# Layer 0 of a two-layer transformer kernel: ternary scales and signs moved to VectorE, part of the key moves to GpSimd, projections planned in halves

## The chip, the cores and the metric

The program runs on all 8 cores of one Trainium2 chip. Four cores share one of the two batch rows; each core does the whole of layer 0 for its row of 1024 positions and a quarter of the positions of layer 1, and no core waits for another. The time is the device time in microseconds (us) of the slowest core; the time of a kernel is the median over runs. A profile is of one execution, and times inside it count from the start of that core's span.

## The reference

The input x is (2, 1024, 256). Layer 0, where the change lies, is (normalisation without weights, H = 16 heads of 16, HIDDEN = 682):

```python
x = x + attention(layernorm(x))        # q, k, v from wq, wk, wv; causal; softmax(q k / 4) v; then wo
x = x + ffn(layernorm(x))

def ternary_quant(w):                  # for each of w1, w3, w2
    s = mean(abs(w))
    return clip(round(w / s), -1, 1) * s

def ffn(x):
    return (silu(x @ w1q.T) * (x @ w3q.T)) @ w2q.T
```

A ternary weight is a sign (-1, 0 or 1: w against s/2 and -s/2) times one scale s for the whole matrix. Layer 1 is a grouped-query attention with rotary and positional terms and a mixture of low-rank experts; the change does not touch it.

## The kernel before

**Stages.** `layer0_attention` (from line 309) is one block in which every engine has its own list of instructions; the next block, `ternary_ffn`, begins when all engines have ended theirs. The signs of w1, w3, w2 (128x1536 each, tiles that the trace calls `queries` and `keys_la`) and the three scales must be ready by then.

**The attention.** Queries and keys are projected for four heads (a quad) and one half of the 1024 positions at a time, values for two blocks of 128 positions at a time: 12 projections, 8 of them for queries and keys. Each has four banks of PSUM in turn (`proj_bank`, bank 4 + n % 4). ScalarE copies a bank as its high part (`evacuate`, lines 619 to 628), VectorE subtracts that from the bank for the low part (`split`, line 528), and a value projection is only copied. Then DMAs between tiles of SBUF spread the 16 rows of every head to where the score matmuls want them (`move`, line 453): 12 DMAs for the queries or the keys of one quad, 8 of the high part and 4 of the low part. For quad 0 each half is moved by itself (12 DMAs a half), for the others both halves at once.

**Units.** A unit is one quad with one half of the queries: (0, 0), (0, 1), (1, 0), ... (3, 1), unit 0 to 7. For each, TensorE first does all scores for the row maxima (items `max`, line 698: queries times keys, with masks by line 706), VectorE reduces them (line 533) and ends the unit's maxima with one small reduction (`neg_max`, line 539). TensorE turns it (item `turn`, line 738), VectorE splits it (lines 547 and 550), and four small DMAs write it as two more rows of the queries (`put_max`, line 462). Then come the couples (scores again, with the maxima subtracted in the matmul), the exponentials on ScalarE (line 639), the mixes (probabilities times values, line 795, all in bank 7, called OUT), and after the last mix of a unit `copy_out` (line 651), the item `out` (line 743) and its division (lines 557 and 564). Four items `pair` apply wo, with residual and row statistics on VectorE (lines 584 and 61).

**The order.** `merge` (line 150) is a planner that runs while the kernel is built. It keeps an estimated time for TensorE, VectorE and ScalarE, with costs written into it, and at every step takes the entry that can start first: a projection, an item, a couple, a mix. All engines then walk the same ORDER, each doing its part of every entry, so the order is fixed on each engine. `loaded(u)` is the estimated time at which the moves of unit u's queries and keys are there; couples start only after all projections. Where TensorE would wait for more than `BUSY + HOP`, in the stretch before the first couple or after the last mix, an entry `busy` puts in matmuls of ones with ones that nobody reads (`keep_busy`, line 803), each fp32 128x128. Before the planned part 40 such matmuls warm the engine up.

**What the change touches.** VectorE sums the magnitudes of the raw weights (`sum_magnitudes`, line 570) right after projections 0 (two of them) and 3 (one). Three items `scale` on TensorE (line 747) add them over the partitions, and `take_scale` (lines 575 to 578) makes s, s/2 and -s/2; in the planner no maximum comes before all three. GpSimd then makes the signs with three instructions for each matrix (lines 513 to 517); it does nothing else after that until the next block. The raw weights are loaded by SyncE (SP, line 480) ahead of the moves. The DMAs of SP and of ScalarE's queue stand in their lists like instructions: a wait in front of one holds up all behind it. ScalarE issues the key moves of quad 0 (`SPREAD`, line 431), in pieces behind its evacuations; SP issues everything else. GpSimd issues no DMA.

Of the kernel before, what the change touches and what calls it, by code (L numbers as in the profile page):

```python
# [4 lines left out]
FP32 = mybir.dt.float32  # L5
FP32R = mybir.dt.float32r
BF16 = mybir.dt.bfloat16
ALU = mybir.AluOpType
# [4 lines left out]
BATCH, SEQ, DM = 2, 1024, 256  # L13
# [136 lines left out]
def merge(units, maxes, couples, groups, group_of, projections):  # L150
# [3 lines left out]
    HOP, MAX_LAG, BUSY = 200.0, 4300.0, 280.0  # L154
# [5 lines left out]
    next_max, next_couple, next_mix, next_project, items = [0, 0], 0, 0, 0, 0  # L160
    turns, outs = [], []
    tail = [("pair", j) for j in range(4)]
    scales = [("scale", n) for n in range(3)]
# [3 lines left out]
    loaded = lambda u: (12500.0, 20000.0, 37000.0, 37000.0, 55000.0)[u] if u < 5 else 0.0  # L167
# [24 lines left out]

    while True:
        choices = []
        if next_project < projections:
            start = max(pe, evacuated[next_project - 4] if next_project >= 4 else 0.0)
            choices.append((start, 3, "project", None))
        at = slot_free[items % 2]
        now = max(pe, at)
        u, i = next_max  # L200
        pending = [(max(now, neg_at[t]), 0, ("turn", t)) for t in turns] + [(max(now, out_at[o]), 1, ("out", o)) for o in outs]
        if scales:
            pending.append((max(now, 12000.0), 0, scales[0]))
        elif 0 in turns:
# [3 lines left out]
        elif not turns:  # L208
            pending += [(max(now, ready_tail(entry)), 3, entry) for entry in tail if ready_tail(entry) is not None][:1]
# [19 lines left out]
        if not choices:  # L229
            return order, taken  # L230
        start, _, kind, what = min(choices, key=lambda c: (c[0], c[1]))
        if next_project == projections and (next_couple == 0 or next_mix == len(groups)) and start - pe > BUSY + HOP:
            order.append(("busy", int((start - pe - HOP) / BUSY)))
        if kind == "project":
            order.append(("project", next_project))
            if next_project in (0, 3):
                order += [("sum", n) for n in ((0, 1) if next_project == 0 else (2,))]
            pe = start + 1860.0
            act = max(act, pe + HOP) + 600.0
            evacuated.append(act + 900.0)  # L240
            next_project += 1
        elif kind == "couple":
            cu, kb, pair, per, q0 = couples[what]
# [69 lines left out]
def layer0_attention(nc, rows, next_rows, x_dram, ident, tables_dram, psum, weights_dram, wo0, wo_sb, ternary, scales):  # L313
# [11 lines left out]
    with ExitStack() as ctx:  # L325
# [46 lines left out]
        MOVES = 16 * QUAD * 6  # L372

# [41 lines left out]
        ORDER, BANKS = merge(UNITS, MAXES, COUPLES, GROUPS, group_of, NP)  # L415
# [15 lines left out]
        SPREAD = {0: [(0, 0, (0, 1))], 1: [(0, 0, (2, 3))], 2: [(0, 1, range(QUAD))], 3: [(1, 0, (0,))], 4: [(1, 0, (1,))],  # L431
# [1603 lines left out]
```

## Time and profile before

| | us |
|---|---|
| median of 3 runs | 414.24 (412.28 to 416.78) |
| the profiled execution | 415.74 |
| its span, core 0 (the slowest) | 413.9 |
| spans of the eight cores | 407.9 to 413.9 |
| busy in core 0's span: TensorE, VectorE, ScalarE, GpSimd | 378.8, 290.7, 217.2, 130.3 |

The span runs from the first to the last instruction of a core; 1.84 us of the execution lie around it. The layer-0 attention takes the first 199.6 us of it. Rows name engines PE (TensorE), PEld (its weight loads), DVE (VectorE), ACT (ScalarE), POOL (GpSimd) and SP (SyncE); a q behind a name is the engine's queue, where DMAs are issued. PEclk is the granted clock of TensorE, as a share of the full one (1.00 is 2.4 GHz, 0.50 is 1.2 GHz).

### The profile page before, as it was taken

What the parts mean: (1) busy time and instruction counts of PE and PEld (TensorE: products, weight loads), DVE (VectorE), ACT (ScalarE), POOL (GpSimd) and SP (SyncE); (2) the same over time, 40 slices, a digit from 0 to 9 for tenths busy, and PEclk for the clock granted to TensorE, in tenths of its full rate; (3) what the DMA queues carried; (4) which work ended last, traced back from release to release, by engine and by line L of the source; (5) the groups of instructions that cost most, each with busy time, mean ns of one, the idle gap of its engine ahead of it and who ended that gap; (6) DMA issues with size and microseconds to landing.
All of it is one profiled execution on the core that took longest, in us unless ns stands there. A gap on an engine that the chain in (4) does not pass through costs nothing. (4 is left out here: it accounts for less than half of the span.)

```text
span 413.9 us, 7146 instructions; the slowest of 8 cores (407.9 to 413.9 us)
## 1 busy us (share of the span) xinstructions
PE 378.8 (92%) x2642; PEld 237.7 (57%) x2642; DVE 290.7 (70%) x495; ACT 217.2 (52%) x369; POOL 130.3 (31%) x112
## 2 busy tenths in 40 slices
PE   8989899899999999899899899399899999999986
PEld 8754444444544544446688677366466565565575
DVE  3535866747788788114757688539999999997863
ACT  1321232355676677885366647276465465678421
POOL 0008995000000000000167003137564564587300
PEclk9996855558999999999999999799999999999999
DMA  6745230340143000000490046604543944631010
GB/s 202 247 109 120 40 64 2 63 80 16 26 75 58 5 2 2 4 2 2 137 352 23 0 108 153 170 17 107 126 103 89 250 100 103 160 89 38 25 52 25
DMA packets 21741, 34.62 MB, mean 84 GB/s; under 512 B 5128, under 2 KB 12296, under 8 KB 21580
## 3 DMA queue, kind: packets, MB, share of 16 engines
q1 hardware_dynamic: 20908, 33.38, 31.7%
q10 hardware_dynamic: 800, 0.80, 0.8%
q8 instruction: 21, 0.34, 0.3%
q14 instruction: 12, 0.10, 0.1%
HBM read 14.96 MB, written 0.72 MB: 38 GB/s over the span
## 5 line engine op out<-in xcount | busy, mean ns | idle before, releaser
L639 ACT ACTIVATE a_probs<-psum 128x512 f32<-128x512 f32 (+2 forms) x160 | 78.9, 561 | 52.7 <-PE psum L706 29.5
L533 DVE TENSOR_REDUCE a_part_max<-psum 128x2 f32<-128x1024 f32 (+2 forms) x80 | 86.5, 1115 | 23.7 <-PE psum L706 11.8
L1320 ACT ACTIVATE arena<-psum 128x896 f32<-128x896 f32 (+4 forms) x48 | 38.9, 811 | 47.8 <-PE psum L1589 47.2
L1286 POOL TENSOR_TENSOR arena<-arena,keep_sb 128x128 f32<-128x128 f32 x64 | 51.2, 818 | 30.3 <-ACT arena L1342 30.3
L1410 DVE TENSOR_TENSOR arena<-arena 128x896 f32<-128x896 f32 (+6 forms) x52 | 48.2, 927 | 3.5 <-PE psum L1610 1.2
L698 PE MATMUL psum<-a_q,a_k 50*128 50x512 f32 (+3 forms) x192 | 43.4, 467 | 4.8 <-ACT a_probs L639 3.0
L795 PE MATMUL psum<-a_probs,a_values 128*17 128x512 f32 (+3 forms) x384 | 45.6, 553 | 1.0 <-ACT a_out_sb L651 1.0
L698 PE MATMUL psum<-a_k,a_q 48*128 48x512 f32 (+3 forms) x192 | 44.6, 490 | 1.9 <-DVEq L552 0.8
L1962 POOL CAST keys_hh<-arena 112x1024 fp32r<-112x1024 f32 x1 | 1.0, 1038 | 137.7 <-DMA arena<-key_aux 137.7
L1588 PE MATMUL psum<-queries,keys_hh 128*128 128x512 f32 (+4 forms) x96 | 37.0, 390 | 7.1 <-DMA queries<-a_q_low 6.3
L698 PEld LDWEIGHTS psum<-a_q,a_k 50*128 50x128 f32 x192 | 20.9, 206 | 38.9 <-ACT a_probs L639 35.7
L1610 PE MATMUL psum<-arena,a_values 128*64 128x512 f32 (+7 forms) x256 | 41.1, 424 | 1.1 <-POOL arena L1286 1.0
L1342 ACT ACTIVATE arena<-arena 128x896 f32<-128x896 f32 (+4 forms) x48 | 40.1, 838 | 0.0
L1276 POOL TENSOR_TENSOR a_swapped<-a_swapped,sin 128x512 f32<-128x512 f32 x16 | 20.5, 1285 | 54.4 <-DVE a_swapped L1361 54.4
L1588 PEld LDWEIGHTS psum<-queries,keys_hh 128*128 128x128 f32 x96 | 18.5, 193 | 24.9 <-issue 20.4
L1589 PE MATMUL psum<-queries,keys_la 128*128 128x512 f32 (+4 forms) x96 | 32.7, 350 | 0.0
L698 PEld LDWEIGHTS psum<-a_k,a_q 48*128 48x128 f32 x192 | 23.0, 232 | 12.7 <-issue 5.6
L1610 PEld LDWEIGHTS psum<-arena,a_values 128*64 128x64 f32 x256 | 13.7, 135 | 14.7 <-issue 8.0
L977 PE MATMUL psum<-xh,queries 128*128 128x512 f32 x48 | 19.2, 400 | 1.9 <-PEq L437 1.2
L1589 PEld LDWEIGHTS psum<-queries,keys_la 128*128 128x128 f32 x96 | 18.7, 195 | 1.4
L977 PE MATMUL psum<-xl,queries 128*128 128x512 f32 x48 | 18.9, 394 | 0.0
L826 PE MATMUL psum<-a_probs 128*128 128x512 f32 x32 | 17.4, 671 | 0.6 <-ACT a_probs L115 0.6
(191 smaller groups left out, 676.5 us busy)
## 6 DMA issues: line engine op xcount, KB each, us to landing
keys_hh<-a_k_high SPq DMA_DIRECT2D x26, 128.0 KB, 2.4
queries<-a_q_high SPq DMA_DIRECT2D x26, 128.0 KB, 2.3
a_raw<-w SPq DMA_DIRECT2D x3, 768.0 KB, 10.1
arena<-wq SPq DMA_DIRECT2D x1, 2048.0 KB, 13.2
a_wo<-wo SPq DMA_DIRECT2D x8, 256.0 KB, 2.8
queries<-a_q_low SPq DMA_DIRECT2D x13, 128.0 KB, 2.4
keys_la<-a_k_low SPq DMA_DIRECT2D x12, 128.0 KB, 2.4
rows<-x SPq DMA_DIRECT2D x4, 256.0 KB, 6.4
```

The source lines that it names most:

```text
L533: nc.vector.reduce_max(part_max[:, u % 2, s, :, pair:pair + per, qb], scores, AXIS.X).then_inc(free, 1)
L639: nc.scalar.activation(to[:, pair:pair + per, par, :], score_bank(c, par, per * (512 - q0)).rearrange("k (b n) -> k b n", b=per), ACT.Exp, ...
L698: last = nc.tensor.matmul(to[par], first, second, start=True, stop=mask is None)
L795: last = nc.tensor.matmul(psum[32 * h:32 * h + HD0 + 1, OUT, q0:512], values[:, kb, QUAD * UNITS[u][0] + h, :], probs[:, g % GROUP_SLOTS, ...
L977: last = nc.tensor.matmul(psum[:, UP[w] + c % 2, :], signs[w][:, k, c * P:c * P + P], part[:, k, i * 512:i * 512 + 512], start=(m == 0), s ...
L1286: nc.gpsimd.tensor_tensor(part, part, keep[:, :].unsqueeze(1).broadcast_to([P, REP, OB]), ALU.mult).then_inc(masks_done, 1)
L1320: nc.scalar.activation(to, scores, ACT.Tanh, scale=1.0 / (30.0 * HD1 ** 0.5)).then_inc(tanhs_done, 1)
L1342: nc.scalar.activation(chunk(s), chunk(s), ACT.Exp, scale=30.0).then_inc(exps_done, 1)
L1410: nc.vector.tensor_tensor(to, to, of, ALU.add).then_inc(adds_done, 1)
L1588: nc.tensor.matmul(to, hh[:, cols], mine[:, 0], start=True, stop=False)
L1589: last = nc.tensor.matmul(to, la[:, cols], mine[:, 1], start=False, stop=True)
L1610: last = nc.tensor.matmul(out[:, :, OB * kb:OWN], values[:, kb, HD1 * g:HD1 * g + HD1], prob(s, kb)[:, :, a, :], start=(kb == 0), stop=(kb ...
```

## The change

- The three sums, the scales and the signs now all stand behind the last unit's maxima. One item `scale` does all three scales. The signs are made by VectorE in two instructions for each matrix, where the planner sees VectorE free; GpSimd's nine instructions are gone.
- The raw weights are loaded by SP behind unit 1's `put_max`.
- The keys of (quad 0, half 1) and of quad 1 are moved by DMAs that GpSimd issues. SP's moves of quad 1's queries stand behind its half of unit 0's `put_max`. ScalarE keeps only the key moves of (quad 0, half 0).
- A query or key projection is planned as two halves; its split is an entry of its own. While unit 0's maxima are open, a projection is put off by up to `PATIENCE`.
- `busy` entries stand wherever TensorE would wait for more than `BUSY + HOP / 2`, up to the first mix, in bank 4 before the first couple and in bank 7 after it; there are none behind the last mix.

```diff
 def merge(...):
-    HOP, MAX_LAG, BUSY = 200.0, 4300.0, 280.0
+    HOP, MAX_LAG, BUSY, PATIENCE = 200.0, 4300.0, 280.0, 500.0
-    scales = [("scale", n) for n in range(3)]
+    scales, signs = [("scale",)], [0, 1, 2]
-    loaded = lambda u: (12500.0, 20000.0, 37000.0, 37000.0, 55000.0)[u] if u < 5 else 0.0
+    loaded = lambda u: (13500.0, 23500.0, 36000.0, 36000.0, 55000.0)[u] if u < 5 else 0.0
+    def split_next():
+        ready, n = splits.pop(0)
+        order.append(("split", n))
+        dve = max(dve, ready) + 690.0
+        evacuated[n] = dve + HOP
...
+        while splits and splits[0][0] <= pe:
+            split_next()
         if next_project < projections:
             start = max(pe, evacuated[next_project - 4] if next_project >= 4 else 0.0)
-            choices.append((start, 3, "project", None))
+            choices.append((start + PATIENCE * (u == 0 and pe > loaded(0)), 3, "project", None))
...
-        if scales:
-            pending.append((max(now, 12000.0), 0, scales[0]))
-        elif 0 in turns:
+        if u > last_unit and not turns and not summed:
+            order += [("sum", n) for n in range(3)]
+            dve = max(dve, pe) + 3 * 1750.0
+            summed.append(dve + HOP)
+        if summed and scales:
+            pending.append((max(now, summed[0]), 0, scales[0]))
+        if signs and not scales and dve <= pe:
+            order.append(("signs", signs.pop(0)))
+            dve = max(dve, pe) + 3400.0
+        if 0 in turns:
             pass
...
-        elif not turns:
+        elif not turns and not scales:
             pending += [(max(now, ready_tail(entry)), 3, entry) for entry in tail if ready_tail(entry) is not None][:1]
...
-        if next_project == projections and (next_couple == 0 or next_mix == len(groups)) and start - pe > BUSY + HOP:
-            order.append(("busy", int((start - pe - HOP) / BUSY)))
+        if next_mix == 0 and next_project == projections and start - pe > BUSY + HOP / 2:
+            order.append(("busy", int((start - pe - HOP / 2) / BUSY), 4 if next_couple == 0 else 7))
         if kind == "project":
-            order.append(("project", next_project))
-            if next_project in (0, 3):
-                order += [("sum", n) for n in ((0, 1) if next_project == 0 else (2,))]
-            pe = start + 1860.0
+            start -= PATIENCE * (u == 0 and pe > loaded(0))
+            order.append(("project", next_project, half))
+            pe = start + (1860.0 if whole(next_project) else 930.0)
...
-        SPREAD = {0: [(0, 0, (0, 1))], 1: [(0, 0, (2, 3))], 2: [(0, 1, range(QUAD))], 3: [(1, 0, (0,))], 4: [(1, 0, (1,))],
-                  5: [(1, 0, (2,))], 6: [(1, 0, (3,))], 7: [(1, 1, (0, 1))], 8: [(1, 1, (2, 3))]}
+        SPREAD = {0: [(0, 0, (0, 1))], 1: [(0, 0, (2, 3))], 2: [(0, 1, range(QUAD))]}
...
             def _(sp):
-                for n in range(3):
-                    sp.dma_start(raw[n][:, :], ternary[n][0].rearrange("p a b -> p (a b)")).then_inc(raw_in[n], 16)
...
+                put_max(sp, 0, (1,))
                 move_quad(1, Q)
-                put_max(sp, 0, (1,))
-                move_quad(1, K)
                 for u in range(1, NU):
                     put_max(sp, u)
+                    if u == 1:
+                        for n in range(3):
+                            sp.dma_start(raw[n][:, :], ternary[n][0].rearrange("p a b -> p (a b)")).then_inc(raw_in[n], 16)
                     if u < 5:
                         move_quad(2 + (u - 1) // 2, (Q, K)[(u - 1) % 2])
...
             def _(pool):
-                    nc.gpsimd.tensor_scalar(signs, raw[n][:, :], half_scale[:, n:n + 1], None, ALU.is_gt).then_inc(sign_steps, 1)
-                    nc.gpsimd.tensor_scalar(raw[n][:, :], raw[n][:, :], minus_half[:, n:n + 1], None, ALU.is_lt)\
-                        .then_inc(sign_steps, 1)
-                    nc.gpsimd.tensor_tensor(signs, signs, raw[n][:, :], ALU.subtract).then_inc(signs_done, 1)
+                for part in range(2):
+                    move(pool, 0, (1,), K, part, moved_to=pool_moved[0])
+                for part in range(2):
+                    move(pool, 1, (0, 1), K, part, moved_to=pool_moved[1])
...
             def _(dve):
+                def take_signs(n):
+                    signs = ternary[n][1]
+                    dve.wait_ge(scaled, 3)
+                    nc.vector.tensor_scalar(signs, raw[n][:, :], minus_half[:, n:n + 1], None, ALU.is_lt).then_inc(sign_steps, 1)
+                    dve.wait_ge(sign_steps, n + 1)
+                    nc.vector.scalar_tensor_tensor(signs, raw[n][:, :], half_scale[:, n:n + 1], signs.bitcast(FP32), ALU.is_gt, ALU.subtract)\
+                        .then_inc(signs_done, 1)
...
             def _(pe):
                         if i == 0:
-                            pe.wait_ge(moved_of(quad, half), MOVES)
+                            if (quad, half) in pool_moves:
+                                pe.wait_ge(moved_of(quad, half), MOVES // 2)
+                                pe.wait_ge(pool_moved[pool_moves[quad, half]], MOVES // 2)
+                            else:
+                                pe.wait_ge(moved_of(quad, half), MOVES)
...
-                        pe.wait_ge(summed, of + 1)
-                        last = nc.tensor.matmul(bank[:, 0, 0:1], ones[:, :], sums[:, of:of + 1], start=True, stop=True)
+                        pe.wait_ge(summed, 3)
+                        last = nc.tensor.matmul(bank[:, 0, 0:3], ones[:, :], sums[:, :], start=True, stop=True)
...
-                        for k in range(KC):
+                        for k in halves:
                             last = nc.tensor.matmul(bank, weights[QK][:, k, quad * P:quad * P + P], xt[:, k, own_cols(at)],
                                                     start=(k == 0), stop=(k == KC - 1))
-                    last.then_inc(product, 1)
+                    if KC - 1 in halves:
+                        last.then_inc(product, 1)
```

## Rows read from the trace of the kernel before

**Rows 1.** The page's slices of the span, each 10.35 us: TensorE's granted clock.

```profile
PEclk9996855558999999999999999799999999999999
```

**Rows 2.** The cores' view: span and mean granted clock.

```profile
core 6: 407.9 us, clock 0.950
```

**Rows 3.** Stretches of core 0: length, engines' busy us (instructions), granted clock, DMA share, GB/s.

```profile
46.00:48.00 2.00, 0.85 (x5) 0.43 (x5) 1.44 (x5) 0.51 (x1) 2.00 (x1) 1.00 0.00 0
48.00:50.00 2.00, 1.87 (x17) 1.35 (x18) 2.00 (x2) 0.32 (x1) 2.00 (x2) 0.68 0.03 6
167.20:191.40 24.20, 23.08 (x221) 11.75 (x218) 4.81 (x15) 18.21 (x39) 0.00 (x0) 1.00 0.01 2
```

**Rows 4.** Two stretches of core 6, the same columns (PE, PEld, DVE, ACT, POOL).

```profile
52.00:54.00 2.00, 1.53 (x16) 0.92 (x16) 2.00 (x3) 1.46 (x3) 1.92 (x2) 0.78 0.61 105
80.00:82.00 2.00, 1.96 (x26) 1.02 (x22) 1.36 (x2) 1.49 (x3) 0.00 (x0) 0.90 0.27 51
```

**Rows 5.** TensorE in order of time, core 0: start, us, what [idle before <-releaser].

```profile
31.94 0.59 PE L747 MATMUL psum<-a_sums,a_ones 128*128 128x1 f32 x2 [2.66 <-DVEq L579]
32.45 0.48 PE L698 MATMUL psum<-a_k,a_q 48*128 48x128 f32 x2
...
46.51 0.50 PE L698 MATMUL psum<-a_k,a_q 48*128 48x512 f32 x2
...
189.95 0.71 PE L803 MATMUL psum<-a_ones 128*128 128x128 f32 x4
...
194.81 3.62 PE L766 MATMUL psum<-own,a_kh 128*128 128x256 f32 x16
```

**Rows 6.** VectorE in order of time, core 0: a split, the ends of units' maxima.

```profile
31.06 0.69 DVE L528 TENSOR_TENSOR a_kl<-psum,a_kh 128x512 fp32r<-128x512 f32 x1 [2.31 <-ACT a_kh L627]
...
45.99 0.17 DVE L539 TENSOR_REDUCE a_neg_max<-a_part_max 128x16 f32<-128x16 f32 x1
70.82 0.19 DVE L539 TENSOR_REDUCE a_neg_max<-a_part_max 128x16 f32<-128x32 f32 x1
...
145.61 0.17 DVE L539 TENSOR_REDUCE a_neg_max<-a_part_max 128x16 f32<-128x16 f32 x1
165.29 0.19 DVE L539 TENSOR_REDUCE a_neg_max<-a_part_max 128x16 f32<-128x32 f32 x1
```

**Rows 7.** ScalarE and its queue in order of time, core 0.

```profile
19.50 3.66 ACTq L453 DMA_DIRECT2D a_k<-a_kh  x4
...
23.23 2.49 ACTq L453 DMA_DIRECT2D a_k<-a_kl  x4
25.77 0.60 ACT L627 ACTIVATE a_kh<-psum 128x512 fp32r<-128x512 f32 x1 [1.97 <-PE psum L821]
...
30.43 0.60 ACT L627 ACTIVATE a_kh<-psum 128x512 fp32r<-128x512 f32 x1 [0.68 <-issue]
```

**Rows 8.** Issues of line 453 from 15 to 40 us: length on SP, landing times.

```profile
L453 SPq DMA_DIRECT2D a_q<-a_kl x9: 587/591/627, 22.3 to 40.0; - x9
...
DMA to landing us min/median/max: 1.9/2.6/5.0
```

**Rows 9.** Stretches of core 0 for line 533 alone: length, VectorE busy (instructions), clock.

```profile
33.40:46.00 12.60, 6.07 (x6) 0.80 0.45 100
```

**Rows 10.** Core 6 in order of time: unit 1's first maxima, ends of units 1 and 7.

```profile
45.33 0.51 PE L698 MATMUL psum<-a_k,a_q 48*128 48x512 f32 x2
...
67.45 0.19 DVE L539 TENSOR_REDUCE a_neg_max<-a_part_max 128x16 f32<-128x32 f32 x1
...
157.13 0.19 DVE L539 TENSOR_REDUCE a_neg_max<-a_part_max 128x16 f32<-128x32 f32 x1
```

**Rows 11.** SP's queue in order of time, core 0: raw weights, quad 2's keys.

```profile
8.03 5.61 SPq L480 DMA_DIRECT2D a_raw<-w  x3
...
90.97 2.49 SPq L453 DMA_DIRECT2D a_k<-xl  x4
```

**Rows 12.** VectorE's line 570: ns min/median/max, first and last start.

```profile
L570 DVE TENSOR_REDUCE a_sums<-a_raw x3: 1742/1753/1754, 18.2 to 27.0; 128x1 f32<-128x1536 f32 x3
```

More of the change, by code:

```diff
@@ L147, in three_pass, with merge @@
     return last
-def merge(units, maxes, couples, groups, group_of, projections):
+def merge(units, maxes, couples, groups, group_of, projections, whole):
     PE_COLUMN, MIX_COLUMN, DVE_COLUMN, ACT_COLUMN = 0.62, 1.75, 1.07, 0.75
-    HOP, MAX_LAG, BUSY = 200.0, 4300.0, 280.0
+    HOP, MAX_LAG, BUSY, PATIENCE = 200.0, 4300.0, 280.0, 500.0
     order = []
@@ L372, in layer0_attention @@
         MOVES = 16 * QUAD * 6
+        pool_moved = [sem(f"pool_moved{n}") for n in range(2)]
+        pool_moves = {(0, 1): 0, (1, 0): 1, (1, 1): 1}
         def max_parts(half):
@@ L437, in layer0_attention, with move @@
         with nc.Block() as block:
-            def move(issuer, quad, halves, which, part, heads=range(QUAD)):
+            def move(issuer, quad, halves, which, part, heads=range(QUAD), moved_to=None):
                 nth = max(part_nth[quad, half] for half in halves)
@@ L601, in _ @@
                 for kind, *rest in ORDER:
-                    if kind == "project":
+                    if kind == "split":
                         split(*rest)
@@ L605, in _ @@
                         sum_magnitudes(*rest)
+                    elif kind == "signs":
+                        take_signs(*rest)
                     elif kind == "item":
@@ L659, in _ @@
                     if kind == "project":
-                        evacuate(*rest)
+                        if rest[1] == 0 and rest[0] not in value_items:
+                            continue
+                        evacuate(rest[0])
                         if rest[0] == 0:
@@ L719, in wait_banks, with item @@
                             pe.wait_ge(free, nth + 1)
-                def item(n, kind, of, i=None):
+                def item(n, kind, of=None, i=None):
                     bank = slot(n)
@@ L840, in _ @@
                     if kind == "project":
-                        if rest[0] > 0:
-                            project(*rest)
+                        n, half = rest
+                        if n > 0:
+                            project(n, range(KC) if n in value_items else (half,))
                     elif kind == "item":
```

50 lines of the change are left out of this document (30 added, 20 removed).

## The prediction

> **What bounds the kernel now.** I read the slices first: full clock but for slices 3 to 9 (counted from 0) and one in layer 1, and half clock in slices 5 to 8, some 52 to 93 us [rows 1]. The cores' view next: core 0 takes 413.9 us, core 6 407.9 at a higher mean clock, with the same program [rows 2]. So where the clock falls is worth some 6 us, and the landmarks to compare are the ends of the units' maxima. Core 0 ends unit 1 at 70.82 and unit 7 at 165.29, 94.5 us [rows 6]; core 6 at 67.45 and 157.13, 89.7 us [rows 10], which is 29.9 us for two units. Core 6 is back at full clock at about 80 us [rows 4], so half clock up to there costs nothing behind unit 1. The stages behind the attention are not touched and keep their time.
>
> Then the order of time around the start. TensorE has projected eight of twelve by 29.3 us and idles 2.66 us in front of a scale item; the first maximum runs at 32.45 [rows 5]. The chain into it: VectorE reads the scales only behind a split that waits for ScalarE, that waits for an evacuation at 30.43 marked "issue", that is, ScalarE was issuing key moves [rows 6, 7]. The maxima themselves don't need the scales. Half clock follows. Later TensorE is busy for only 0.85 us of 46 to 48, and the clock is at half from 48 to 50 on [rows 3]; core 6 falls at 52 to 54, busy 1.53 of 2 us [rows 4].
>
> **The change part by part.**
>
> *Unit 0's maxima.* They need the moves of (quad 0, half 0). ScalarE's last four stay as they are, issued from 23.23 to 25.72 [rows 7], landing 2.6 us later [rows 8]: 28.3. From there VectorE has six reductions, 6.07 us [rows 9], two splits at 0.69 and the small reduction, 0.17 [rows 6], behind some 0.6 us of the first matmuls: 28.3 + 0.6 + 6.07 + 1.38 + 0.17 = 36.5, against 45.99. The half projections fill TensorE's waits in between, 0.9 us each instead of 1.9, so that a maximum waits less for one. If the landing takes its longest, 5.0 us [rows 8], this is 38.9 and still ahead of what follows.
>
> *What is late next: GpSimd's key moves.* Unit 1's maxima need the keys of (quad 0, half 1). GpSimd can start behind the evacuation that ends at 25.77 + 0.60 = 26.4 [rows 7], and GpSimd is free, since its nine sign instructions are gone. No row shows a DMA issued by GpSimd. Bounds for one issue: SP's 0.59 us for the same kind of move [rows 8], and 5.61 / 3 = 1.87, SP's costliest issue, of the raw weights [rows 11]. I take 0.9, by the nearest row, four key moves on ScalarE in 3.66 us [rows 7]. Twelve issues and a landing: 26.4 + 10.8 + 2.6 = 39.8. The ends of the range are 36.1 and 51.4. Before, unit 1's first maximum stood at 46.51 [rows 5], so 6.7 of the 9.5 us survive this step. The next twelve (keys of quad 1) land 10.8 us later, at 50.6, and SP's queries of quad 1, now behind unit 0's `put_max`, issue from some 40 us for 12 x 0.59 = 7.1 and land at 50; unit 2 wants both only at the end of unit 1, past 60. VectorE's write over the old keys waits for GpSimd's moves too, and is later still.
>
> *Unit 1's maxima* take from first matmul to last reduction 24.3 us on core 0 [rows 5, 6], 22.1 on core 6 [rows 10], and at full clock, for unit 7 with unit 6's couples beside it, 19.7 from end to end [rows 6]. One more split falls into them than before: 0.7. Which of the three applies depends on the clock. For it: the fillers now stand in every gap up to the first mix, and dense half projections stand among the first maxima. Against it: between the first mix and unit 1's couples there is nothing that fills, VectorE alone needs some 16 us there, and that stretch was at half clock on both cores. I take core 6's: 39.8 + 22.1 + 0.7 = 62.6, a gain of 8.2 us over 70.82.
>
> *Units 2 to 7* at core 6's pace: 89.7 for 94.5, a gain of 4.8. This holds if the clock is back within 13 us of unit 1's end, as on core 6 (67.45 to about 80).
>
> *The raw weights on SP* stand behind unit 1's `put_max`, with 5.61 us of issue [rows 11] ahead of quad 2's queries, unit 2's `put_max` and quad 2's keys. The keys' last issue ended at 93.46 [rows 11], 22.6 us behind unit 1's end; with 5.6 more and 2.6 for landing this is 30.8, and two units at full pace take 29.9: up to 0.9 us of wait once at unit 4. I take 0.5. Unit 2's `put_max` is 5.6 us later as well, but its couples come behind all those of unit 1. That the loads no longer stand in front of the first moves can only help; I take nothing for it.
>
> *VectorE in the tail.* From 167.2 to 191.4 it is busy 4.81 of 24.2 us [rows 3]: 19.4 us free. It gets three sums at 1.75 [rows 12], 5.25; three scale steps, 0.45; and six sign instructions over the same 1536 columns, at 1.75 like the sum, or for the one with two inputs 3 x 0.69 = 2.07 like the split [rows 6], 10.5 to 11.5. That is 16.2 to 17.2, so it fits with 2 to 3 us left, because TensorE, 23.08 of 24.2 us busy there, covers it. If the last pair of instructions stands in front of the last `out`, the end is late by up to 3.8. Between 0 and 3.8 I take 0.5.
>
> *The fillers behind the last mix go.* Ten matmuls of ones, two groups of which the first is shown, bridged TensorE's waits near 190 and 191 [rows 5]. Without them the stretch looks like 46 to 48 us. If the clock falls, the last 3.62 us of matmuls [rows 5] take up to twice as long; 0 to 3.6, I take 0.5.
>
> *Sum.* 413.9 - 8.2 - 4.8 + 0.5 + 1.0 = 402.4 us of span. The profiled execution took 1.84 us beside its span and was 1.5 above the median of the three runs, so 402.4 + 1.84 - 1.5 = 402.7 us. About 1% is what a measurement of this kernel can tell from no change.
>
> **The rivals.**
>
> *The clock holds throughout.* Then unit 1 ends at 39.8 + 19.7 + 0.7 = 60.2, and the span is 413.9 - 10.6 - 4.8 + 1.5 = 400.0, time 400.3. For it: from 103 us on the slices of core 0 hold full clock through the same kind of unit [rows 1]. Against it: the unfilled stretch behind the first mix, and eight cores, of which the slowest counts.
>
> *Half clock for as long as on core 0.* Unit 1 ends at 39.8 + 24.3 + 0.7 = 64.8, nothing is gained behind it, and SP's queue has time: 413.9 - 6.0 + 1.0 = 408.9, time 409.2. For it: the slowest core was of this kind. Against it: the fall at 48 followed a gap that is now filled.
>
> *Slower: GpSimd's issues take long.* At 1.87 us for each, unit 1's first maximum stands at 51.4. TensorE takes its list in order, so remaining projections and couples stand behind it, the clock falls as it did behind the 2.66 us, and unit 1 ends at 51.4 + 24.3 = 75.7: 413.9 + 4.9 + 1.0 = 419.8, time 420.1. It decides from 26.4 + 12 x + 2.6 = 46.5, x = 1.46 us. For it: nothing in the trace shows that GpSimd issues as fast as SP. Against it: 1.46 is over twice the median of the other two queues. The Trainium skill, "SBUF — State Buffer", section "SBUF: two separate sides", warns that a DMA issued by GpSimd starves while VectorE runs an instruction that takes both of its SBUF ports. By its example of about 3.1 us instead of 0.62, twelve issues would take 37 us, and by an estimate from that page the time would be near 435. No row here has such a pair; what VectorE runs there, reductions and splits, reads PSUM [rows 6].
>
> *The gain is given back in the tail.* Half clock as on core 0, with the tail at 3.8 + 3.6 instead of 1.0: 409.2 + 6.4 = 415.6. Against it are the 2 to 3 us left on VectorE.
>
> **How the numbers follow.** Forecast 0.42, clock holds 0.23, half clock as on core 0 0.17, tail 0.10, GpSimd slow 0.08. Low end: the clock holds, GpSimd issues at 0.59 (then VectorE's 36.5 and the turn set the start, about 1.5 earlier) and the tail costs nothing, 400.3 - 2.5, about 397.5. High end: half clock as on core 0 with 3 us more in the tail, 412. This leaves out GpSimd slow and most of the tail case. Faster by over 1% (below 410.1): 0.42 + 0.23 + 0.12 of the 0.17 = 0.77; within 1%: the other 0.05 and the tail, 0.15; slower: 0.08.
>
> **What would show it.** In the profile of the changed kernel: the first maximum near 28.3 and no wait of 2 us ahead of it; unit 0's maxima ended near 36.5; unit 1's first maximum near 39.8 on a GpSimd DMA; unit 1 ended near 62.6 and unit 7 some 90 us later; the twelve GpSimd issues 0.9 us each; half clock ended within 13 us of unit 1's end on every core; no wait on the last `out` behind a sign instruction. It is wrong if unit 1's first maximum stands later than 46.5, if the half clock on the slowest core lasts past 90 us, or if VectorE is still at the signs when the last `out` is there.

## The result and the profile after

The changed kernel takes 408.24 us (median of 4 runs, 407.54 to 412.12) beside 414.23 us (412.28 to 416.78) for the kernel before on the same chip; the ratio is 0.989, with a 95% interval of 0.984 to 0.994. It is faster, by 1.1%, where 2.8% was forecast. Runs in which one die was disturbed are left out of this ratio and of those below.

The profiled execution took 408.21 us. First lines of its page, with the granted clock by slices (each is 406.4 / 40 = 10.2 us) and GpSimd's own queue of DMAs:

```profile
span 406.4 us, 7125 instructions; the slowest of 8 cores (403.2 to 406.4 us)
...
PEclk9999985799999997798999999699999999999999
...
q0 software_dynamic: 768, 1.18, 1.3%
```

Half clock fills slices 5 to 8 in [rows 1]; here it is parts of slices 5 to 7, some 58 to 76 us, and the clock falls again in slices 15, 16 and 18, which were at full clock before. The timeline of TensorE on core 0, as in [rows 5] (start, duration, line, out<-in, in brackets the idle time ahead and what ended it):

```profile
29.00 0.33 PE L735 MATMUL psum<-a_k,a_q 48*128 48x128 f32 x2
...
38.81 0.27 PE L779 MATMUL psum<-ident,a_neg_max 128*16 128x128 f32 x1
39.01 0.50 PE L735 MATMUL psum<-a_k,a_q 48*128 48x512 f32 x2
...
57.55 0.27 PE L779 MATMUL psum<-ident,a_neg_max 128*16 128x128 f32 x1 [0.78 <-DVE a_neg_max L563]
...
60.80 0.69 PE L735 MATMUL psum<-a_k,a_q 48*128 48x384 f32 x2 [0.76 <-DVE a_part_max L557]
...
152.42 0.28 PE L779 MATMUL psum<-ident,a_neg_max 128*16 128x128 f32 x1
...
157.24 1.22 PE L735 MATMUL psum<-a_q,a_k 50*128 50x512 f32 x4 [2.31 <-DMA a_q<-a_max_low]
...
180.35 0.63 PE L784 MATMUL psum<-ident,a_out_sb 128*128 128x128 f32 x4 [0.81 <-ACT a_out_sb L686]
182.54 1.14 PE L795 MATMUL psum<-ident,a_kl 128*128 128x128 f32 x8 [1.56 <-DVE a_kl L588]
...
185.71 4.16 PE L807 MATMUL psum<-own,a_kh 128*128 128x256 f32 x16
191.12 0.47 PE L1021 MATMUL psum<-xh,queries 128*128 128x512 f32 x1 [1.25 <-PEq L465]
```

The first maximum runs at 29.00 without a wait (32.45 behind 2.66 us of idling in [rows 5]); unit 1's first maximum follows unit 0's turn at once, at 39.01 (46.51). Then look at the last turn, at 152.42, and at the waits behind it. VectorE on the same core, as in [rows 6]:

```profile
37.28 0.17 DVE L563 TENSOR_REDUCE a_neg_max<-a_part_max 128x16 f32<-128x16 f32 x1
...
57.22 0.19 DVE L563 TENSOR_REDUCE a_neg_max<-a_part_max 128x16 f32<-128x32 f32 x1
...
148.17 0.19 DVE L563 TENSOR_REDUCE a_neg_max<-a_part_max 128x16 f32<-128x32 f32 x1
...
152.73 0.28 DVE L571 CAST a_max_high<-psum 16x128 fp32r<-16x128 f32 x1 [3.12 <-PE psum L779]
...
153.48 5.07 DVE L594 TENSOR_REDUCE a_sums<-a_raw 128x1 f32<-128x1536 f32 x3 [0.15 <-DVE a_max_low L574]
...
178.90 1.01 DVE L620 TENSOR_SCALAR keys_la<-a_raw,a_minus_half 128x1536 fp32r<-128x1536 f32 x1
179.94 1.82 DVE L622 SCALAR_TENSOR_TENSOR keys_la<-a_raw,a_half_scale,keys_la 128x1536 fp32r<-128x1536 f32 x1
181.68 0.25 DVE L581 RECIPROCAL a_recip<-psum 128x16 f32<-128x16 f32 x1
```

Unit 1 ends at 57.22 (70.82 before), unit 7 at 148.17 (165.29). Core 0's span falls from 413.9 to 405.7, and the landmarks say where:

| stretch, core 0 | before | after | difference | forecast |
|---|---|---|---|---|
| start to unit 1's end | 70.8 | 57.2 | -13.6 | -8.2 |
| to unit 7's end | 94.5 | 91.0 | -3.5 | -4.3 |
| to the first feed-forward matmul | 34.4 | 43.0 | +8.6 | +1.0 |
| the rest | 214.2 | 214.6 | +0.4 | 0 |

All eight cores show the third row: 34.4 to 36.0 us before, 40.1 to 43.9 after. This stretch, from unit 7's end to the first feed-forward matmul, is called the tail below. So over 17 us were gained and half of that was given back in the tail. On core 0, 24.7 us from unit 7's end to the last mix became 31.4, and 9.7 from there to the feed-forward became 11.6.

The reason for the first of these stands in the order that the planner writes out. From the last maximum of unit 7 on, TensorE's list is (a mix or couple as unit and block of keys, turn and out by unit):

```
before:  mix 5.7, couples 6.0 and 6.1, turn(7), mix 6.0, couples 6.2 and 6.3, mix 6.1, out(5)
after:   mix 5.7, couple 6.0, out(5), couples 6.1, mix 6.0, couples 6.2 and 6.3, mix 6.1, turn(7)
```

The planner's own estimates show why. Maxima take two pairs of PSUM banks in turn, 0 and 1 or 2 and 3, and behind the last maximum an `out` may only go to bank 0 while couples are left. Before the change three scale items stood ahead of all maxima. The last maximum then fell on banks 0 and 1, so that the last turn and out(5) were both estimated to start when it was done, and the planner's rank put the turn first. Without the three it falls on banks 2 and 3, bank 0 is free earlier, and out(5) gets in ahead by 0.6 us of the planner's own estimate. The turn then stands behind everything that could still run: 152.42 - 148.17 = 4.25 us behind the small reduction. In the kernel before it came 1.0 us behind the one at 165.29 [rows 6]:

```profile
166.29 0.28 PE L738 MATMUL psum<-ident,a_neg_max 128*16 128x128 f32 x1
```

The row maxima land late, TensorE idles 2.31 us at 157.24 in front of unit 7's couples, and the clock is at half from 156 to 166.

### The profile page after: what moved, and what is told of

Same layout as the page of the kernel before. It is cut to its first block and busy times, and to the rows that moved or that the text cites. A ratio compares the mean times of both kernels' runs of the same rounds, so it can differ in the third digit from the quotient of the medians.

```text
span 406.4 us, 7125 instructions; the slowest of 8 cores (403.2 to 406.4 us)
## 1 busy us (share of the span) xinstructions
PE 370.1 (91%) x2634; PEld 233.4 (57%) x2634; DVE 297.4 (73%) x495; ACT 217.5 (54%) x369; POOL 105.8 (26%) x127
## 3 DMA queue, kind: packets, MB, share of 16 engines
q1 hardware_dynamic: 20524, 32.59, 31.9%
## 5 line engine op out<-in xcount | busy, mean ns | idle before, releaser
L557 DVE TENSOR_REDUCE a_part_max<-psum 128x2 f32<-128x1024 f32 (+2 forms) x80 | 86.1, 1114 | 15.1 <-PE psum L743 10.2
L1330 POOL TENSOR_TENSOR arena<-arena,keep_sb 128x128 f32<-128x128 f32 x64 | 50.3, 804 | 30.3 <-ACT arena L1386 30.3
L735 PE MATMUL psum<-a_q,a_k 50*128 50x512 f32 (+3 forms) x192 | 42.1, 452 | 5.4 <-DMA a_q<-a_max_low 2.4
L836 PE MATMUL psum<-a_probs,a_values 128*17 128x512 f32 (+3 forms) x384 | 43.3, 526 | 1.0 <-ACT a_out_sb L686 1.0
L735 PEld LDWEIGHTS psum<-a_q,a_k 50*128 50x128 f32 x192 | 20.0, 195 | 40.1 <-ACT a_probs L674 34.6
L1632 PE MATMUL psum<-queries,keys_hh 128*128 128x512 f32 (+4 forms) x96 | 36.9, 390 | 6.7 <-DMA queries<-a_q_low 5.9
L735 PE MATMUL psum<-a_k,a_q 48*128 48x512 f32 (+3 forms) x192 | 39.2, 433 | 1.5 <-DVE a_part_max L557 1.2
L1386 ACT ACTIVATE arena<-arena 128x896 f32<-128x896 f32 (+4 forms) x48 | 40.1, 838 | 0.0
L735 PEld LDWEIGHTS psum<-a_k,a_q 48*128 48x128 f32 x192 | 20.0, 196 | 12.6 <-DVE a_part_max L557 5.3
L867 PE MATMUL psum<-a_probs 128*128 128x512 f32 x32 | 15.6, 611 | 0.6 <-ACT a_probs L115 0.6
```

The source lines that it names most:

```text
L557: nc.vector.reduce_max(part_max[:, u % 2, s, :, pair:pair + per, qb], scores, AXIS.X).then_inc(free, 1)
L735: last = nc.tensor.matmul(to[par], first, second, start=True, stop=mask is None)
L836: last = nc.tensor.matmul(psum[32 * h:32 * h + HD0 + 1, OUT, q0:512], values[:, kb, QUAD * UNITS[u][0] + h, :], probs[:, g % GROUP_SLOTS, ...
L1330: nc.gpsimd.tensor_tensor(part, part, keep[:, :].unsqueeze(1).broadcast_to([P, REP, OB]), ALU.mult).then_inc(masks_done, 1)
L1386: nc.scalar.activation(chunk(s), chunk(s), ACT.Exp, scale=30.0).then_inc(exps_done, 1)
L1632: nc.tensor.matmul(to, hh[:, cols], mine[:, 0], start=True, stop=False)
```

## The experiments

Theory A: the flipped order explains the tail. Theory B: VectorE's new load does. Theory C: the fillers missing behind the last mix do. The first four runs tell these apart; the others take the gain at the start into its parts. Middle of the eight cores (least to most), from one profile each, in us:

| kernel | unit 0's end | unit 1's end | unit 7's end | unit 7's end to last mix | last mix to feed-forward |
|---|---|---|---|---|---|
| before | 45.6 (44.6 to 47.8) | 69.7 (67.4 to 70.8) | 161.6 (157.1 to 165.3) | 24.8 | 9.7 |
| after | 37.1 (36.1 to 37.9) | 57.0 (56.0 to 57.8) | 148.0 (146.0 to 149.4) | 31.0 | 11.6 |
| e1_turn_first | 36.8 | 56.8 | 148.7 (146.7 to 149.0) | 26.5 | 13.0 |
| e2_small_signs | 40.9 | 60.8 | 151.7 | 30.3 | 9.7 |
| e3_tail_fill | 36.8 | 56.7 | 147.6 | 31.1 | 10.4 |
| e4_turn_fill | 36.9 | 56.8 | 148.6 | 26.5 | 13.1 |
| e5_signs_early | 37.2 | 57.1 | 148.8 | 26.2 | 13.5 |
| e6_no_gpsimd | 36.9 (36.3 to 37.7) | 58.0 (56.8 to 58.9) | 149.4 | 30.9 | 11.5 |
| e7_whole | 37.6 (37.3 to 38.6) | 57.3 (57.0 to 58.3) | 146.6 (146.2 to 148.0) | 30.2 | 11.2 |
| e8_old_fill | 36.5 (36.2 to 37.6) | 60.3 (59.6 to 61.4) | 154.0 (149.7 to 156.1) | 31.2 | 11.7 |
| e9_ternary_early | 39.0 (37.6 to 43.0) | 68.2 (63.9 to 71.1) | 159.2 (154.0 to 165.6) | 24.8 | 9.7 |
| e10_best | 38.0 | 57.7 | 147.1 (146.7 to 149.3) | 26.8 | 9.7 |
| e11_gap_fill | 37.9 | 57.6 | 146.8 (143.9 to 152.9) | 26.9 | 9.7 |
| e12_ternary_only | 39.1 (38.2 to 40.8) | 61.5 (58.4 to 63.1) | 153.9 (150.0 to 154.6) | 30.1 | 10.2 |
| e13_raw_later | 37.9 | 57.6 | 145.0 (144.3 to 148.9) | 26.9 | 9.7 |

**The last turn first.**

```diff
- ... [(max(now, out_at[o]), 1, ("out", o)) for o in outs]
+ ... [(max(now, out_at[o]), 1, ("out", o)) for o in outs if last_unit not in turns]
```

> The changed kernel with one edit in the planner: the last unit's turn comes ahead of unit 5's out, as in the kernel before. Counted from the end of unit 7's maxima to the second row normalisation of line 93 behind it, the kernel before took 36.9 us (core 0), the changed one 46.5 (core 7). Theory A, the order: TensorE ran dry for 2.3 us because the turn of unit 7 stood some 4 us late, and the clock fell for 10 us; this run takes 39 to 40 us there, has no half clock between 155 and 170 us, and a time near 402. Theory B, VectorE's load: the three sums and the signs hold the tail up; this run gains 1 us at most, time 407 to 408. Theory C, the fillers missing behind the last mix, is open to both: some 2 us are left at the end of the attention in this run.

The ratio to the kernel before is 0.976 (0.969 to 0.983), and 4.5 of the 6.2 us ahead of the last mix come back: the turn is at 150.35, and unit 7's couples no longer wait for the row maxima. Of the 1.7 us that stay, most goes with the clock: cores 2 and 4, at full clock there, take 25.4 us, the five cores with 3.4 us of half clock 26.5, and the one with 6.8 us 28.1. The time, 405.1 to 405.8 us, is not the 402 of theory A: the end gets worse, 13.0 us. TensorE and VectorE on core 0:

```profile
150.35 0.38 PE L779 MATMUL psum<-ident,a_neg_max 128*16 128x128 f32 x1
...
175.95 0.63 PE L784 MATMUL psum<-ident,a_out_sb 128*128 128x128 f32 x4 [0.81 <-ACT a_out_sb L686]
179.59 1.41 PE L795 MATMUL psum<-ident,a_kl 128*128 128x128 f32 x8 [3.01 <-DVE a_kl L588]
```

```profile
175.95 1.01 DVE L620 TENSOR_SCALAR keys_la<-a_raw,a_minus_half 128x1536 fp32r<-128x1536 f32 x1
177.00 1.82 DVE L622 SCALAR_TENSOR_TENSOR keys_la<-a_raw,a_half_scale,keys_la 128x1536 fp32r<-128x1536 f32 x1
178.73 0.25 DVE L581 RECIPROCAL a_recip<-psum 128x16 f32<-128x16 f32 x1
```

The last out's transpose ends at 176.58, and its reciprocal starts at 178.73, straight behind the signs of the third matrix. The clock is at half from 180 to 184.

**The signs small, and fillers at the end.** In e2 the sums and signs take 12 of the 1536 columns; GpSimd sets the signs to ones in its first instructions, which delays the start by some 4 us, so only stretches are compared.

```diff
- nc.vector.tensor_reduce(sums[:, n:n + 1], raw[n][:, :], ...
+ nc.vector.tensor_reduce(sums[:, n:n + 1], raw[n][:, 0:12], ...
- nc.vector.tensor_scalar(signs, raw[n][:, :], minus_half...
+ nc.vector.tensor_scalar(signs[:, 0:12], raw[n][:, 0:12], minus_half...
```

> The changed kernel in the same order, but the sums and sign instructions of VectorE work on 12 of the 1536 columns, so that nearly all their time is gone; the other columns of the signs are set to one by GpSimd early, so the scales and the signs are not those of the weights. Theory A: the wait of 2.3 us ahead of unit 7's couples and the half clock behind it stay, and the stretch from the end of unit 7's maxima to the second normalisation stays at 45 to 46.5 us. Theory B: it falls to 40 us or less. The last out no longer waits behind a sign instruction: 0.7 us.

Ahead of the last mix hardly anything comes back (30.3 us of 31.0), behind it all does (9.7). So B holds for the end alone, worth 1.9 us. In e3 fillers stand behind the last mix again, in bank 6; in e4 the same on top of e1.

```diff
- if next_mix == 0 and next_project == projections and ...
+ if next_mix in (0, len(groups)) and next_project == projections and ...
```

> The changed kernel with matmuls of ones behind the last mix again, in bank 6. Theory C: the fall of the clock at about 184 us goes and the stretch from the last mix's end to the first matmul of the next block falls from 11.6 us to 9.7; the time falls by 2 us, the half clock at 157 to 167 us stays. Theories A and B: no more than that 2 us.

> Both edits, the turn of unit 7 first and matmuls of ones behind the last mix. Theories A and C together: 37 to 38 us from the end of unit 7's maxima to the second normalisation, as in the kernel before with its lighter VectorE, and a time of 399 to 401. Theory B: 405 or more.

The fillers gain 1.2 us of the 1.9 behind the last mix in e3, whose single run (409.2 us) is no faster all the same. In e4 they gain nothing, with 0.982 (0.976 to 0.988) and 406.4 to 409.1 us, where theory B had 405 or more: behind two groups of six matmuls TensorE still waits 2.4 us on core 0, and the clock falls near 180 us on the other seven cores. C is at most a follower of B.

**The signs earlier.** e1 with the signs allowed onto VectorE 1.5 us sooner:

```diff
- if signs and not scales and dve <= pe:
+ if signs and not scales and dve <= pe + 1500.0:
```

> The order of e1_turn_first, and the sign matrices put into VectorE's order as soon as the estimate has VectorE no more than 1.5 us behind TensorE, so that signs 2 stand before the second pair's copy and not directly ahead of the last output division. Theory B at the end (the two sign instructions of matrix 2, 1.0 and 1.82 us, stand ahead of the last reciprocal and keep the last pair 3 us from TensorE, whose clock then halves): the stretch from the last mix to the first feed-forward matmul falls from 12.9 us (e1) to 9.6 to 10.5, no half clock near 180 us, ratio to before about 0.970. Rival (the last division waits for its own transpose, or the clock falls at 180 us for lack of matmuls anyway): that stretch stays within 0.5 us of 12.9 and the ratio within 0.003 of e1's 0.976. Second rival (the signs, put earlier, hold back the mask or the pair copies in units 6 and 7): from unit 7's end to the last mix grows from 26.5 us by as much as the end gains.

A miss: 13.5 us, ratio 0.979 (0.972 to 0.986). That is about what the first rival had, but not for its reasons: TensorE's wait is still there, and the reciprocal waits neither for its own transpose, which ends at 177.60, nor for the clock, but behind other work on VectorE (core 0):

```profile
177.00 0.60 PE L784 MATMUL psum<-ident,a_out_sb 128*128 128x128 f32 x4
180.25 1.27 PE L795 MATMUL psum<-ident,a_kl 128*128 128x128 f32 x8 [2.65 <-DVE a_kl L588]
```

```profile
177.28 0.69 DVE L608 TENSOR_TENSOR rows<-psum,rows 128x512 f32<-128x512 f32 x1 [2.56 <-PE psum L807]
178.12 0.75 DVE L61 BATCH_NORM_STATS2 stats<-rows 128x6 f32<-128x256 f32 x2
178.90 0.38 DVE L68 BATCH_NORM_AGGREGATE mean_var<-stats 128x2 f32<-128x6 f32 x4
179.32 0.17 DVE L71 TENSOR_SCALAR var_eps<-mean_var 128x4 f32<-128x4 f32 x1
179.40 0.25 DVE L581 RECIPROCAL a_recip<-psum 128x16 f32<-128x16 f32 x1
```

With the signs out of the way, the planner had put the second pair's product right in front of the last out, and the statistics of its rows, 2.1 us, now stand where the signs stood. What must be ahead of time is everything on VectorE in front of that reciprocal.

**The parts of the start.** e6 gives GpSimd's key moves back to ScalarE and SP, e7 plans every projection whole, e8 takes the old filler rule; each is the changed kernel otherwise.

```diff
- pool_moves = {(0, 1): 0, (1, 0): 1, (1, 1): 1}
+ pool_moves = {}
```

> The changed kernel with its 24 GpSimd key moves given back: group 0's to ScalarE's spread queue and SyncE's, group 1's spread over ScalarE's items and the rest on SyncE, as before the change; sums, scales and signs stay on VectorE, halves stay. Theory (the GpSimd moves clear ScalarE and SyncE in the first unit, half of the gain of units 0 and 1): unit 0's end 3 to 6 us later than the changed kernel's 35.9 to 37.6, unit 1's end 6 to 10 us later than its 55.8 to 57.5. Rival (the scale work that left ScalarE and the halved projections are the whole gain, and the moves lie in gaps): both unit ends within 1.5 us of the changed kernel's. The tail (unit 7's end to the first feed-forward matmul) stays at 42 to 44 us in either case, as the order of its work is the same.

```diff
- pe = start + (1860.0 if whole(next_project) else 930.0)
+ pe = start + 1860.0
```

> The changed kernel with every projection planned whole again, not in halves. Theory (halves let a score couple in between two halves of a projection, worth 1 to 3 us in unit 0 and nothing behind it): unit 0's end 1 to 3 us later than 35.9 to 37.6, unit 1's end moved by the same, later distances between unit ends unchanged within 1 us, the tail 42 to 44 us. Rival (the halves are what brings unit 0's nine microseconds): unit 0's end 5 us or more later. Second rival (the halves do nothing): all unit ends within 0.7 us.

```diff
- if next_mix == 0 and next_project == projections and start - pe > BUSY + HOP / 2:
+ if next_couple == 0 and next_project == projections and start - pe > BUSY + HOP:
```

> The changed kernel with the filler rule of before: filler matmuls only ahead of the first score couple, and only in longer gaps. Theory (the new fillers keep TensorE's clock up between unit 0's couples and its first mix, so that the clock falls at 58 us and not at 48): the clock falls between 40 and 52 us, and units 1 to 3 end 2 to 8 us later than the changed kernel's (55.8 to 57.5, 63.8 to 66.3, 86.0 to 89.4). Rival (the clock is kept by the earlier work itself): fall at 57 to 62 us, unit ends within 1 us. The tail stays at 42 to 44 us in either case.

e6: the theory fell and its rival held, GpSimd's moves do nothing for unit 0 and 1.0 us for unit 1. e7: no theory had it. Without the halves unit 0 ends 0.4 us later, but unit 3 and all behind it 1.4 us earlier. The halves seem to lose that time: unit 3 ends 31.1 to 31.9 us behind unit 1 (middle core) in the changed kernel and e1 to e6, which all have halves, and 29.4 and 29.9 behind it in e7 and e10, which have not. The half clock in that stretch lasts 10.2 us on six cores of e7 and 13.6 or more on seven of the changed kernel. e8 went by its theory. Windows of core 0, the changed kernel first and then e8 (columns: window, its length, busy time of TensorE, its weight loads, VectorE, ScalarE, GpSimd, granted clock, DMA share, GB/s):

```profile
44.00:46.00 2.00, 1.77 (x22) 1.50 (x20) 2.00 (x3) 1.28 (x1) 0.00 (x0) 1.00 0.31 56
46.00:48.00 2.00, 2.00 (x20) 1.38 (x20) 2.00 (x3) 1.20 (x3) 0.00 (x0) 1.00 0.55 95
48.00:50.00 2.00, 2.00 (x24) 1.11 (x23) 2.00 (x3) 1.79 (x4) 0.00 (x0) 1.00 0.55 100
```

```profile
44.00:46.00 2.00, 1.52 (x18) 1.19 (x18) 2.00 (x3) 1.20 (x1) 0.00 (x0) 1.00 0.57 103
46.00:48.00 2.00, 1.64 (x16) 0.96 (x14) 2.00 (x3) 1.29 (x3) 0.00 (x0) 0.82 0.59 105
48.00:50.00 2.00, 2.00 (x18) 1.14 (x22) 1.91 (x2) 1.49 (x4) 0.00 (x0) 0.50 0.54 100
```

Sixteen filler matmuls by the trace's count (eight in e8) keep TensorE busy here and the clock up; without the other eight it falls at 46 to 49 us on every core instead of 58 to 61. That is worth 3.3 us at unit 1's end and 5.9 at unit 7's; the single run of e8 took 417.5 us.

**The ternary work.** e9 is e6 with the sums, scales and signs back in their old places; e12 is the kernel before with this part of the change alone.

```diff
+ if scales:
+     pending.append((max(now, 12000.0), 0, scales[0]))
...
+ if next_project in (0, 3) and half == 0:
+     order += [("sum", n) for n in ((0, 1) if next_project == 0 else (2,))]
```

> The kernel of e6_no_gpsimd with the ternary work put back where it was before the change: raw weights loaded ahead of the first moves, sums behind projections 0 and 3, three scale items ahead of the first maximum, signs by GpSimd. Halved projections, the later splits, the planner's new constants and the new filler rule stay. Theory (the scale items ahead of the maxima are what held unit 0, neither GpSimd's moves nor the halves): unit 0 ends at 43 to 47 us as in the kernel before, instead of 36 to 38, and unit 1 at 64 to 70. Rival (the new projection order and constants brought it): unit 0 ends by 39.5. For the tail, theory (the flipped order of the last turn comes from the number of scale items ahead of it): the order written out has the last turn ahead of out(5) again, and with no ternary work there unit 7's end to the first feed-forward matmul is 34 to 37 us; rival (the tail is longer for lack of fillers behind the last mix): 40 us or more.

> The kernel before with one part of the change alone: the sums, scales and signs behind the last unit's maxima, on VectorE, the raw weights loaded behind unit 1's row maxima; ScalarE and SyncE keep all key moves, projections stay whole, fillers as before. Theory (this part brings the gain at the start and also the loss in the tail, since its one scale item in the place of three turns round the order of the last turn and out(5)): unit 0 ends at 36 to 40 us, unit 1 at 57 to 63, the clock falls between 44 and 52 us as in e8_old_fill, the tail is 41 to 44 us, time 404 to 413, ratio 0.975 to 0.997. Rival (the parts only work together): unit 0 ends after 42 us, and with the longer tail the time is above that of the kernel before, ratio over 1.005.

In e9 unit 0 ends at 39.0, as the rival had it, but unit 1 at 68.2, as the theory had it, 10.2 us behind e6; the last turn is first again and the tail is back at 34.5 us, with no fillers behind the last mix. The time, 416.0 us, is that of the kernel before (415.9 on that chip). In e12 the start gains 6.5 us at unit 0 and 8.2 at unit 1, the order of the last turn is flipped, the tail is 40.3 us, and nothing is left: 1.002 (0.997 to 1.006). The theory had the parts nearly right and the net too good. So this one part of the change carries most of the gain at the start and 5.9 of the 8.2 us that the tail loses; the other parts without GpSimd's moves (e9) lose nothing there. At unit 0 the gains of e9 and e12, 6.6 and 6.5 us, don't add up, as the whole change gains 8.5; at unit 1 the new fillers add to what e12 has (e8).

**Put together.** e10 has e1's order, whole projections, and the signs costed shorter, so that the planner places them and the second pair well ahead of the last out.

```diff
- if signs and not scales and dve <= pe:
+ if signs and not scales and dve <= pe + 1500.0:
-     dve = max(dve, pe) + 3400.0
+     dve = max(dve, pe) + 1500.0
```

> Three findings together: projections whole, the last turn ahead of other outs, and the signs placed early enough (two of three ahead of the first pair, the second pair well ahead of the last out). Theory: unit ends as in e7_whole (unit 7 at 146 to 148 us), 26 us from there to the last mix, 9.6 to 10.5 us on to the first feed-forward matmul, spans 395 to 400, a time of 397 to 401 us, ratio 0.957 to 0.967. Rival (what e7 gains in unit 3 is given back, and the end waits for something else on VectorE): last mix to feed-forward 12 us or more, ratio no better than e1_turn_first's 0.976.

The stretches are as expected and the end is back at 9.7 us, without any filler there. The time is not quite: 402.6 to 407.7 us, 0.975 (0.969 to 0.980). Its profiled run had spans of 396.6 to 400.7; the slowest core of each run decides.

e11 adds fillers where the clock still falls, between out(0) and unit 1's first mix.

```diff
- if next_mix == 0 and next_project == projections and ...
+ open_out = next_mix < len(groups) and groups[next_mix][1] == 0 and (next_mix == 0 or out_at[groups[next_mix][0] - 1] <= pe)
+ if open_out and next_project == projections and ...
```

> The kernel of e10_best with fillers also between out(0) and unit 1's first mix, where TensorE waits for VectorE's reductions and the clock falls at 57 to 62 us. Theory (idle time is what makes the clock fall there): no half clock between 55 and 75, unit 3's end 1 to 3 us earlier against unit 1's end than in e10_best (there expected 29.5 us), time 1 to 3 us less. Rival (the stretch is set by VectorE whatever the clock): half clock gone or shorter, unit ends and time within 0.7 us of e10_best. Second rival (the fillers delay the maxima): units 2 and 3 end later by 0.5 to 2 us.

The clock holds to 86 us on all cores and unit 3 ends 2.4 us earlier, as the theory has it, and yet the ratio is 0.980 (0.974 to 0.986), no better than e10. Core 1, TensorE's timeline and windows:

```profile
84.85 0.26 PE L742 MATMUL psum<-a_eye,a_mask_k 64*128 64x64 bf16 x4
87.02 0.33 PE L734 MATMUL psum<-a_k,a_q 48*128 48x128 f32 x2 [1.91 <-DMA a_k<-xl]
```

```profile
84.00:88.00 4.00, 1.99 (x39) 1.37 (x33) 1.94 (x4) 2.35 (x5) 0.00 (x0) 1.00 0.27 49
88.00:92.00 4.00, 4.00 (x29) 2.02 (x28) 1.51 (x5) 1.74 (x4) 0.00 (x0) 0.60 0.03 7
92.00:100.00 8.00, 8.00 (x74) 4.28 (x72) 3.92 (x4) 2.83 (x6) 0.00 (x0) 0.50 0.48 89
```

Unit 4's first maximum waits for quad 2's keys, 1.3 to 2.3 us on six cores, and on cores 1 and 3 the clock is then at half for 17 us. Only cores 5 and 6, without this wait, have spans of 395 us. Ahead of these keys on SP stand the raw weights. e13 moves their loads:

```diff
- if u == 1:
+ if u == 5:
      for n in range(3):
          sp.dma_start(raw[n][:, :], ...
```

> The kernel of e11_gap_fill with the raw weights loaded behind unit 5's row maxima instead of unit 1's. Theory (in e11 the raw weights stand ahead of quad 2's moves on SyncE's queue and of their data on the DMA engines, so that the keys come 1.3 to 2.3 us late for unit 4 on six cores, and the clock falls behind that wait): no wait over 0.8 us at unit 4's first maximum on any core, full clock from 55 to 125 us, all spans at 394 to 398 as on cores 5 and 6 of e11, time 396 to 400, ratio 0.952 to 0.964. Rival (the moves themselves are too slow once the units run at full clock, whoever stands ahead of them): a wait of 0.8 us or more stays on four cores or more, and the time stays within 1.5 us of e11's 406.

The wait is gone on all eight cores, seven spans are at 394.3 to 398.3 (on the eighth, 403.2, the clock fell at 65 to 75), and the ratio is 0.965 (0.962 to 0.968), with all runs but the profiled one (405.0) at 399.5 to 401.6 us. The theory holds but for that core; this kernel beats both e10 and e11, and its interval lies clear of the changed kernel's.

## Why the prediction was wrong

**Unit 0's maxima** had the right numbers: first maximum 29.00 (28.3 forecast; on this core x landed later, its first statistics at 5.75 instead of 4.29), end 37.28 (36.5). By the middle of the eight cores, first maximum and time from there to the unit's end: before 32.4 and 12.7, changed 28.8 and 8.3, e12 (ternary work alone) 27.6 and 11.6, e9 (the new planning alone, with ternary work and key moves in their old places) 30.8 and 8.2. So the ternary work clears the way, as argued from the wait for the scale item, and the new planning makes the unit shorter. That its half projections do so is not borne out: with whole ones (e7) it takes 8.5.

**GpSimd's moves** were mis-sized. The forecast had unit 1's first maximum wait for them until 39.8, and that it runs at 39.01 is luck. The issues on core 0:

```profile
27.09 4.01 POOL L481 DMA_DIRECT2D a_k<-a_kh  x8 [12.72 <-ACT a_kh L662]
31.09 1.91 POOL L481 DMA_DIRECT2D a_k<-a_kl  x4
33.00 3.81 POOL L481 DMA_DIRECT2D a_k<-a_kh  x8
36.80 1.91 POOL L481 DMA_DIRECT2D a_k<-a_kl  x4
```

On average each took 0.48 to 0.50 us, less than the lower bound of 0.59; the maximum at 39.01 waited only for its place in the order. The slower rival did not come about: the Trainium skill, "SBUF — State Buffer", section "SBUF: two separate sides", was weighed there, and beside these issues VectorE ran reductions and splits out of PSUM and one small reduction of 0.17 us, so no run here shows the pair that it warns of.

**Unit 1** was taken at 22.1 + 0.7 us from its first maximum to its end; it took 57.22 - 39.01 = 18.2, because the clock held until unit 1 was over. That is the rival "clock holds" for this unit, 2.2 us better than its 19.7 + 0.7, and e8 shows that the new fillers hold the clock.

**Units 2 to 7** took 91.0 us for the 89.7 forecast. The half clock that the forecast wanted to end within 13 us of unit 1's end ended 12 to 20 us behind it, and within 13 on one core alone. With whole projections (e7) the same units take 89.2 us on core 0.

**The raw weights on SP** were charged 0.5 us for a wait at unit 4. The changed kernel shows none, and the three issues cost 1.39 us where 5.61 were assumed:

```profile
61.33 1.39 SPq L522 DMA_DIRECT2D a_raw<-w  x3
...
80.87 2.48 SPq L481 DMA_DIRECT2D a_k<-xl  x4
```

The place was right all the same: e11 and e13 show the wait as soon as the stretch ahead of it is faster.

**The tail** is the step that failed, as a term of +1.0 us that measured +8.6. The prediction took the order of the last stretch as it stood and asked only whether VectorE's instructions fit into its free 19.4 us. They were even cheaper than charged, 2.83 us for a matrix's two sign instructions instead of 3.5 to 3.8. But the planner runs again with other items, and what it wrote out for TensorE changed. About 4.5 us are the late turn (e1), about 2 the signs in front of the last out (e2). Ahead of the last mix 1.7 us stay in e1 and 2.0 in e10, for the most part as half clock in e1; cores 3 and 6 of e10, at full clock there, still take 26.2 us, and what holds them was not taken apart. The forecast named the signs in front of the last out, at 0.5 of a possible 3.8 us, and one of its signs of being wrong came about: on core 0 the last out is transposed by 180.98, and its reciprocal starts at 181.68, behind the signs. The fillers behind the last mix, charged 0.5, are worth 1.2 us while that wait is there (e3) and nothing once it is gone (e10). The rival "given back in the tail" had the right place and, at +7.4 us, nearly the right size, but its causes were half clock and VectorE alone. That core 0's span misses its forecast by only 3.3 us (405.7 for 402.4) is luck in part: the stretches ahead of the tail gained 4.6 us more than forecast and hide that much of its 7.6 us.

## What to carry to other kernels

Where a planner writes out the order, a change of its entries changes the order far away from the edit: run the planner alone, before and after, and compare the lists of every stretch, since no profile of the kernel before can show it. When work moves into a stretch with free time, the sum of the free time is not the question; look at which instruction stands in front of the one that another engine waits for. And a gain early in a kernel makes transfers late that were in time before, so judge each edit again after the one ahead of it.

## What the runs showed of the hardware

A DMA issued by GpSimd cost 0.48 to 0.50 us on average here, less than SP's 0.59 for the same kind. VectorE compared 1536 columns with one scalar per partition in 1.01 us, while the sum over as many took 1.69 and the two-input form 1.82. On TensorE, half clock is not a state of little work: in e11 core 1 was busy for 8.00 of 8.00 us at half clock behind one wait of 1.91 us, and the same wait, 1.3 us long, left the clock at full on core 0 and halved it on core 3 for 17 us. A gap of that size is a risk, not a fixed price.
